# Mixer to attention: the first stacks, a value projection, the last output and its residual moved across a block boundary

### What is the reference?

```python
x = _layernorm(x + _L0_attn_ref(x, ...))        # state-space mixer, 4 heads of 64
x = _layernorm(x + _L0_xattn_ref(x, ctx, ctx, mask, ...))
x = _layernorm(x + _L0_ffn_ref(x, ...))         # 16 experts, 4 chosen, and a shared one

def _L0_xattn_ref(queries, keys, values, mask, Wq, bq, Wk, bk, Wv, bv, Wo, bo):
    q = split_heads(queries @ Wq + bq)          # 16 heads of 8
    k = split_heads(keys @ Wk + bk)
    v = split_heads(values @ Wv + bv)
    scores = jnp.einsum('bhqd,bhkd->bhqk', q, k) / jnp.sqrt(jnp.float32(HD))
    scores = jnp.where(mask, jnp.float32(-1000000000000000.0), scores)
    attn = jax.nn.softmax(scores, axis=-1)
    ctx = jnp.einsum('bhqk,bhkd->bhqd', attn, v)
    return ctx.transpose(0, 2, 1, 3).reshape(b, sq, d) @ Wo + bo
```

### What was edited?

`part_third` is GpSimd's third part, `part_first` and `part_second` are ScalarE's, `part_rest` is VectorE's remainder between them. In the mixer's last group GpSimd makes the thirds of group 0 before its own `inputs_of` sums; SyncE loads all of group 0's stacks there (keys' first half, store of the queries, keys' second half, queries), and group 1's key store goes to the attention block. TensorE projects group 0's values (into bank PG, which is the attention's U0) and makes the last mixer output in the mixer's block, ahead of group 1's query projection. Group 1's values are projected behind the first four score products. VectorE makes y before group 1's `x1T_lo`, and the last residual sum ahead of all maxima. The negative diagonal `neg_i` is made at the start of the kernel. `stack`, `store_parts`, `project` and `mixer_output` are unchanged.

```diff
@@ setup of the mixer, gpsimd
+                pool.memset(a.neg_i[:, :], 0.0).then_inc(s_off, 1)
+                pool.wait_ge(s_off, 2)
+                pool.affine_select(out=a.neg_i[:, :], in_=a.neg_i[:, :], compare_op=ALU.not_equal, fill=MASKED, base=0,
+                                   pattern=[[1, P]], channel_multiplier=-1)
@@ mixer, sync, last group
                     store_parts(sp, a, 0, 0, 1)
-                    store_parts(sp, a, 0, 0, 0)
                     sp.wait_ge(a.ones, 1)
                     sp.wait_ge(a.stored[1].sem[0], a.stored[1].at(0, 0))
+                    stack(sp, a, 0, 0, 1, a.first[1])
+                    store_parts(sp, a, 0, 0, 0)
+                    stack(sp, a, 0, 1, 1, a.first[1])
+                    sp.wait_ge(a.stored[0].sem[0], a.stored[0].at(0, 0))
                     for half in range(2):
-                        stack(sp, a, 0, half, 1, a.first[1])
-                    store_parts(sp, a, 1, 1, 1)
+                        stack(sp, a, 0, half, 0, a.first[0])
@@ mixer, scalar
                     if not left and b == 3:
+                        x1T_hi(act, a, 1, P0)
                         part_second(act, a, 1, 1)
-                        x1T_hi(act, a, 1, P0)
@@ mixer, gpsimd
+                if not left:
+                    part_third(pool, a, 0, 1)
                 inputs_of(g, 2)
                 if left:
                     for b in range(GS - 1):
                         causal(pool, g + 1, b)
                 else:
-                    part_third(pool, a, 0, 1)
+                    part_third(pool, a, 0, 0)
                 inputs_of(g, 3)
...
                 if not left:
-                    part_third(pool, a, 0, 0)
                     normalise(g - 1)
                     part_third(pool, a, 1, 1)
@@ mixer, vector
                         part_rest(dve, a, 1, 1, P1)
-                        x1T_lo(dve, a, 1, P0)
...
                 for k in range(2):
                     dve.scalar_tensor_tensor(y[:, k, :], ...)
+                if not left:
+                    x1T_lo(dve, a, 1, P0)
@@ mixer, tensor
+                if left:
+                    first_scores(g + 1, 1 - par)
+                else:
+                    project_v(pe, t, a, 0, PG)
+                mixer_output(pe, t, g, PO)
                 if not left:
                     pe.wait_ge(a.dve[1].sem, a.dve[1].at(1))
                     project(pe, a, 1, 0, P1)
-                if left:
-                    first_scores(g + 1, 1 - par)
-                    mixer_output(pe, t, g, PO)
@@ attention, sync
-            sp.wait_ge(a.stored[0].sem[0], a.stored[0].at(0, 0))
-            for half in range(2):
-                stack(sp, a, 0, half, 0, a.first[0])
+            store_parts(sp, a, 1, 1, 1)
             store_parts(sp, a, 1, 1, 0)
@@ attention, gpsimd
-            pool.memset(zeros[:, :], 0.0).then_inc(g_init, 1)
-            pool.wait_ge(g_init, 1)
-            pool.affine_select(out=neg_i[:, :], in_=zeros[:, :], ...).then_inc(g_init, 1)
             masks(0, 0, (0, 1))
...
             pool.memset(v_d[:, 1], 0.0).then_inc(g_init, 1)
+            pool.memset(zeros[:, :], 0.0).then_inc(g_init, 1)
@@ attention, vector
             part_rest(dve, a, 1, 0, TT1)
+            dve.wait_ge(t["out_mm"].sem, t["out_mm"].at(NG - 1))
+            dve.wait_ge(t["x_in"].sem[1], t["x_in"].at(NG - 1, 1))
+            residual_sum(dve, NG - 1, PO, t["xres1"][:, :, :], x1_out, t["x1_res"], res)
             first_maxima(0)
             first_maxima(1)
             split_maxima(0, 0)
-            dve.wait_ge(t["out_mm"].sem, t["out_mm"].at(NG - 1))
-            dve.wait_ge(t["x_in"].sem[1], t["x_in"].at(NG - 1, 1))
-            residual_sum(dve, NG - 1, PO, t["xres1"][:, :, :], x1_out, t["x1_res"], res)
             first_maxima(2)
             first_maxima(3)
             split_maxima(0, 1)
...
-            values(0, 0, PF)
+            values(0, 0, U0)
...
-            values(1, 1, U0)
+            values(1, 1, PF)
@@ attention, tensor
-            project_v(0, 0, PF)
-            project_v(1, 1, U0)
             stacked(0, 0, 0)
-            pe.wait_ge(g_init, 2)
             for b in range(2):
                 for p in range(2):
                     first_scores(b, p)
-            mixer_output(pe, t, NG - 1, PO)
+            project_v(pe, t, a, 1, PF)
             max_rows(0, 0, (t["x1_res"].sem, t["x1_res"].at(NG - 1, 0)))
             stacked(0, 0, 1)
```

More of the change, by code:

```diff
@@ L172, in projection_tensors @@
     a.c_hl, a.xT_hl = sb("c_hl", [P, 2, GT], F32R), sb("xT_hl", [P, 2, GT], F32R)
+    a.neg_i = sb("neg_i", [P, P], BF16)
+    a.p_v = sem("v_mm")
     a.part = sb("q_part", [P, 3, GT], BF16), sb("k_part", [P, 3, GT], BF16)
@@ L253, in project, with project_v @@
     mm.then_inc(a.mm[which].sem, 1)
+def project_v(pe, t, a, par, bank):
+    for b in range(GS):
+        mm = pe.matmul(bank[:, b * P:(b + 1) * P], a.cin[:, par, b * P:(b + 1) * P], t["w_v"][:, :], start=True, stop=True)
+    mm.then_inc(a.p_v.sem, 1)
 def store_parts(sp, a, g, par, which):
@@ L918, in _ @@
         def _(pe):
-            for s in (a.p_x, *a.mm):
+            for s in (a.p_x, a.p_v, *a.mm):
                 s.prime(pe)
@@ L1029, in attention @@
         w_v, w_o, b_v, b_o, cin = t["w_v"], t["w_o"], t["b_v"], t["b_o"], a.cin
-        neg_i = sb("neg_i", [P, P], BF16)
+        neg_i = a.neg_i
         zeros = sb("zeros", [P, P])
@@ L1058, in attention @@
         v_split = sem("max_parts", 8)
-        p_v = sem("v_mm")
+        p_v = a.p_v
         p_s, p_t, p_u = sem("score_mm", 4 * GS), sem("scoreT_mm", 4 * GS), sem("pv_mm", GS)
@@ L1103, in group @@
                         stacks(g + 2, par, half)
-            sp.wait_ge(a.stored[0].sem[0], a.stored[0].at(0, 0))
-            for half in range(2):
-                stack(sp, a, 0, half, 0, a.first[0])
+            store_parts(sp, a, 1, 1, 1)
             store_parts(sp, a, 1, 1, 0)
-            sp.wait_ge(g_init, 3)
+            sp.wait_ge(g_init, 1)
             stacks(1, 1, 0)
@@ L1167, in group @@
                     biased(g + 1)
-            pool.memset(zeros[:, :], 0.0).then_inc(g_init, 1)
-            pool.wait_ge(g_init, 1)
-            pool.affine_select(out=neg_i[:, :], in_=zeros[:, :], compare_op=ALU.not_equal, fill=MASKED, base=0,
-                               pattern=[[1, P]], channel_multiplier=-1).then_inc(g_init, 1)
             masks(0, 0, (0, 1))
@@ L1178, in _ @@
             pool.memset(v_d[:, 1], 0.0).then_inc(g_init, 1)
+            pool.memset(zeros[:, :], 0.0).then_inc(g_init, 1)
             pool.memset(ones_s[:, :, :, :], 0.0).then_inc(g_init, 1)
-            pool.wait_ge(g_init, 6)
+            pool.wait_ge(g_init, 5)
             pool.affine_select(out=ones_s[:, :, :, :], in_=ones_s[:, :, :, :], compare_op=ALU.not_equal, fill=1.0, base=0,
@@ L1400, in _ @@
             split_maxima(0, 1)
-            dve.wait_ge(g_init, 4)
-            values(0, 0, PF)
-            dve.wait_ge(g_init, 5)
-            values(1, 1, U0)
+            dve.wait_ge(g_init, 2)
+            values(0, 0, U0)
+            dve.wait_ge(g_init, 3)
+            values(1, 1, PF)
             statistics(dve, NG - 1, t["x1_res"], dve_passed, res, stats, mv)
@@ L1411, in _ @@
         def _(pe):
-            for s in (p_v, p_s, p_t, p_u, p_c, p_mt, p_o, p_b, e.p_x, e.p_l, e.p_c, e.p_u, e.p_w):
+            for s in (p_s, p_t, p_u, p_c, p_mt, p_o, p_b, e.p_x, e.p_l, e.p_c, e.p_u, e.p_w):
                 s.prime(pe)
[L1415 to L1418, removed]
             def x1T(g):
@@ L1436, in values @@
                 pe.wait_ge(v_q.sem, v_q.at(g, 0))
-                project_v(g, par, PF)
+                project_v(pe, t, a, par, PF)
             def stacked(g, par, half):
@@ L1600, in _ @@
             max_rows(0, 1, (a_mt.sem, a_mt.at(0, 0)))
-            pe.wait_ge(g_init, 11)
+            pe.wait_ge(g_init, 10)
             both(0, 0, 0, 4, 0)
```

### Where does the old version spend its time?

How to read it: one execution, slowest core, us unless ns; L and a number is a source line. 1 busy time by engine, 2 the same in 40 slices (tenths; PEclk the granted TensorE clock), 3 DMA queues, 4 the chain that set the end, 5 groups by cost and what they waited for, 6 DMA issues and landing times. The chain is left out here.

```text
span 631.0 us, 17616 instructions
## 1 busy us (share of the span) xinstructions
PE 573.7 (91%) x6280; PEld 480.2 (76%) x6280; DVE 462.6 (73%) x1142; ACT 279.4 (44%) x548; POOL 226.8 (36%) x288
## 2 busy tenths in 40 slices
PE   5769999999999666999999999788999999999994
PEld 5647887887788564787777887667888888888884
DVE  2856777876877558687787788665787787877863
ACT  2355645655664323565575554343233223233220
POOL 4234336426624574325444547732022022021022
PEclk9979999999999967999999999899999999999998
DMA  7122122112211473544545545000010010110000
GB/s 226 58 75 85 40 67 66 55 55 56 66 51 34 116 203 90 141 135 145 165 136 151 142 118 176 7 5 35 2 34 3 32 33 1 33 34 0 18 18 17
DMA packets 43088, 46.14 MB, mean 73 GB/s; under 512 B 5056, under 2 KB 31328, under 8 KB 43024
## 3 DMA queue, kind: packets, MB, share of 16 engines
q1 hardware_dynamic: 41104, 42.57, 23.0%
q0 software_dynamic: 704, 1.92, 1.1%
q10 hardware_dynamic: 1216, 0.79, 0.5%
HBM read 32.48 MB, written 10.94 MB: 69 GB/s over the span
## 5 line engine op out<-in xcount | busy, mean ns | idle before, releaser
L1978 PE MATMUL bank<-xT_hl_c,w_up 128*128 128x512 f32 x432 | 118.1, 409 | 2.4 <-ACTq L67 2.4
L1899 ACT ACTIVATE sg<-bank 128x512 f32<-128x512 f32 x72 | 42.9, 596 | 105.0 <-PE bank L1978 91.4
L1978 PEld LDWEIGHTS bank<-xT_hl_c,w_up 128*128 128x128 f32 x432 | 76.1, 189 | 15.8 <-ACTq L67 2.6
L1206 ACT ACTIVATE prob<-bank 128x512 f32<-128x512 f32 x128 | 69.4, 595 | 42.3 <-PE bank L1459 35.9
L1302 DVE TENSOR_REDUCE nmax<-bank 128x4 f32<-128x512 f32 x112 | 72.0, 685 | 20.9 <-PE bank L1459 19.6
L1994 PEld LDWEIGHTS bank<-w_down,hid 128*128 128x128 f32 x576 | 74.6, 191 | 5.7
L141 POOL TENSOR_TENSOR rstd<-mv,norm_c 128x4 f32<-128x4 f32 x24 | 5.1, 214 | 198.8 <-DVE mv L135 175.8
L1994 PE MATMUL bank<-w_down,hid 128*128 128x128 f32 x576 | 75.6, 275 | 0.0
L1932 DVE TENSOR_TENSOR gu<-sg,bank 128x512 f32<-128x512 f32 x64 | 43.8, 684 | 22.0 <-ACT sg L1899 12.3
L1449 PE MATMUL bank<-neg_i,mask 64*128 64x256 bf16 x512 | 50.9, 277 | 9.6 <-DVE nmax L1310 3.0
L787 POOL TENSOR_TENSOR w_tok<-xg 128x256 f32<-128x256 f32 x32 | 23.7, 742 | 96.5 <-DVE xg L861 96.2
(11 more groups left out here) (220 smaller groups left out, 1184.1 us busy)
## 6 DMA issues: line engine op xcount, KB each, us to landing
rows<-sum_rows_scratch SPq DMA_DIRECT2D x32, 256.0 KB, 3.2
k_stack<-k_scratch SPq DMA_DIRECT2D x32, 128.0 KB, 2.7
q_stack<-q_scratch SPq DMA_DIRECT2D x32, 128.0 KB, 2.8
k_scratch<-k_part SPq DMA_DIRECT2D x16, 192.0 KB, 2.4
q_scratch<-q_part SPq DMA_DIRECT2D x16, 192.0 KB, 2.4
x<-xT_in SPq DMA_DIRECT2D x8, 256.0 KB, 8.4
mask<-mask_in SPq DMA_DIRECT2D x8, 256.0 KB, 3.1
xres<-x_in SPq DMA_DIRECT2D x8, 256.0 KB, 3.7
```

The source lines that it names most:

```text
L1206: act.activation(prob[:, b % 2, ORDER[n], :, :], (TT0, TT1)[n % 2][:, :], ACT.Exp, scale=XD ** -0.5)\
L1899: act.activation(sg[:, k, :], GG[k][:, :], ACT.Silu).then_inc(a_s.sem, 1)
L1978: mm = pe.matmul(bank[:, :], w_up[:, which, a, c, :], xT_hl[par][:, v, :], start=(n == 0), stop=(n == 2))
```

### How fast was the old version?

| | before |
|---|---|
| median of 3 runs | 632.46 us (632.45 to 633.66) |
| profiled execution | 632.69 us, span 631.0 us |
| PE busy | 573.7 us (91%) |
| VectorE busy | 462.6 us (73%) |
| ScalarE / GpSimd busy | 279.4 us / 226.8 us |
| mean granted TensorE clock | 0.975 |
| in 220 to 225 us: PE / DVE / ACT / POOL busy, clock | 1.39 / 0.82 / 1.32 / 1.66 us of 5, 0.52 |
| in 235 to 240 us: PE / DVE / ACT / POOL busy, clock | 2.56 / 4.00 / 1.01 / 1.88 us of 5, 1.00 |
| in 250 to 260 us: PE / DVE / ACT / POOL busy, clock | 10.00 / 7.10 / 7.25 / 3.46 us of 10, 1.00 |

### Faster or slower?

New time over old: 0.9958, so close to no change.

| | after | before, runs beside it |
|---|---|---|
| median, 20 runs each | 631.45 us (629.36 to 634.48) | 634.45 us (632.45 to 637.90) |
| ratio | 0.9958, 95% interval 0.9943 to 0.9973 | |
| profiled execution | 634.02 us, span 632.3 us | 632.69 us, span 631.0 us |
| mean granted TensorE clock in it | 0.964 | 0.975 |
| 220 to 225 us: PE / DVE / ACT / POOL busy, clock | 1.36 / 2.85 / 1.32 / 2.45 us, 0.96 | 1.39 / 0.82 / 1.32 / 1.66 us, 0.52 |

The kernel is 0.42% faster (0.27 to 0.57), which is about 2.7 us of 634.45; the medians themselves lie 3.0 us apart. The three runs of the kernel before with the median of 632.46 us are among its 20. So the traces are used for where things stand at the block boundary, and the times for the total.

A forecast was written before the change was run, and what follows sets the result against it. Latency, a chain of hand-offs between mixer and attention, was taken as the bound. Maxima 1.8 us sooner, transpose 2.5, stacked-maxima loads less: 1.9 us lasting, from 632.46 to 630.5 us, range 629.2 to 632.4.

The forecast's parts named there:

- the first block's end: Mixer block's handover to attention, at 221.58 us before: predicted to end about 1 us later.
- The step on SyncE's queue: Mixer's end: a store needs 4.57 us before its stack may be issued; query landed at about 218.5, loads to about 222.1.
- The step that takes the projections in front of the scores as a price: Attention's start: taking away 3.64 us of projections brings scores at about 224.7 instead of 227.25, maxima 1.8 us sooner.
- The residual: VectorE's last residual sum, moved ahead of the first maxima: the transpose comes 2.5 us sooner, the maxima 1.8 us.
- The step on ScalarE's copy of the context: Before the stacked maxima's loads: the copy waits for a load issued about 1 us later, so these gain less.
- That the lead lasts: Through the attention to the end: 1.9 us in all lasts, because TensorE is full from 250 us on.

### Why the total was right and three of its steps were not

**Forecast and outcome.** 630.5 us were forecast, 1.9 us below 632.46, the median of three runs of the kernel before. Measured were 631.45 us and, against 20 runs beside it (median 634.45), a ratio of 0.9958 (0.9943 to 0.9973), which is 1.7 to 3.6 us. Total and direction held. But the total is in part luck: the first block's end was forecast 2.2 us too late, and a wait of VectorE that took back 3.3 us was not in the sum. The two errors largely cancelled.

**Main cause.** The measured gain is that of the earlier boundary between the mixer's and the attention's block, and a smaller one of the residual sum that no longer stands behind the split of the maxima. The attention block began at 220.41 instead of 221.58 us. GpSimd's train of third part, mask cast and five memsets follows the start of the block at a nearly fixed distance: the third part waits for ScalarE's second part and started 2.93 us behind VectorE's first instruction of the block both before (222.05 to 224.98) and after (220.79 to 223.72). That the diagonal `neg_i` is no longer made ahead of it gained nothing there. VectorE's first cast of the maxima could not finish before the memsets did: it ended at 232.09 against 232.05 us after the change and at 233.19 against 233.16 us before, and 0.03 to 0.04 us behind the last memset in all six profiled executions in which it was a cast. So the end of that cast moved with the boundary, by 1.10 us, and with it the first transpose of the maxima on TensorE, which came 1.83 us sooner. With the earlier boundary alone, projections, output product and residual left in their old places, the transpose came 1.29 us sooner and the kernel took 0.9976 of the time before (0.9953 to 0.9998). With everything but the boundary's part it came 0.59 us sooner and the ratio was 0.9983 (0.9960 to 1.0006).

**The step on SyncE's queue failed: the real wait is shorter.** The prediction took the 4.57 us from the issue of the key store to that of the key stack as what a store needs, used it for the keys and again for the queries, and so had the boundary about 1 us later. In those 4.57 us the same queue also issued the query store, until 215.81, and the key stack followed at 215.91. The real wait for the keys, measured after the change, is 3.30 us. For the queries it is at most 3.51 us (212.75 to 216.26), because the queue was taken by the second half of the key stack until 216.22. The boundary came 1.17 us sooner. The 2.03 us from there to the first product held (2.05, 220.41 to 222.46), so the scores started at 222.46 instead of the 224.7 that were forecast.

**The step that takes the projections in front of the scores as a price failed.** The prediction counted their removal as what the change gains, which the boundary then partly costs. With both projections put back in front of the scores, the scores started 3.06 us later and the transpose of the maxima at the same place, 18.71 against 18.75 us behind the last mixer product. What the scores gained VectorE spent waiting: the cast took 3.68 us beside GpSimd's memsets, against 0.18 us for the same cast later and 0.42 us in the kernel before. With the split's casts written as max(x, x), a two-input instruction, the first of them started at the same time and took 0.19 us, the transpose came 4.15 us sooner, and the ratio to the kernel before went to 0.9925 (0.9901 to 0.9949). In that form the projections did count, 2.77 us at the transpose. The prediction asked when VectorE's maxima start, but not what its next instruction shares with GpSimd. This fits the Trainium skill, "SBUF — State Buffer", section "Who interferes with whom": a cast can enter a mode that uses the port pair shared with GpSimd, where whoever issues first blocks the other fully, while a two-input instruction meets only GpSimd's reads. The 0.19 us beside memsets, which read nothing, agree.

**The residual** was right in sign: moving it from between the rounds of maxima gave about 0.54 us at the transpose (1.83 less the 1.29 with the boundary alone; by the rows of the two kernels 0.73, 1.83 less the 1.10 of the cast's end), against 0.7 us (2.5 less 1.8) forecast. Ahead of the maxima it could cost nothing at the transpose, because the cast waited anyway.

**The step on ScalarE's copy of the context failed too.** The copy was said to stand in front of the loads of the stacked maxima, with a load of its own issued 1 us later, so that they gain less than the transpose. In the changed kernel the copy ended at 235.55 and the loads were issued at 238.14; the load of the context was issued at 231.46 instead of 233.36, sooner and not later. The loads of the stacked maxima came 2.61 us sooner (240.75 to 238.14), more than the transpose's 1.83: from the store of the maxima to their load it took 3.68 us (234.46 to 238.14) instead of 4.56 (236.19 to 240.75), and why is open. The copy became the limit only with the casts as max(x, x): it started at 234.69, after 4.58 us of waiting for its load, and the stack loads were issued at 234.69.

**That the lead lasts** was right: it was 1.83 us at the first transpose and 1.9 us at the 14th and 15th of 16. At the second transpose it was 1.33 us (242.20 to 240.87). From the first transpose to the second round of maxima 1.38 us passed instead of 0.90, with TensorE granted 0.50 of its clock after the change and 1.00 before. Those 0.48 us were back at the first product with the stacked maxima (1.81 us sooner), and what held that product in the kernel before was not isolated.

**What stays open.** At the boundary 1.8 us are accounted for, and the ratio says 1.7 to 3.6. Whether there is more than the 1.8 us can't be told from runs that scatter by 5 us. Part of that scatter goes with the granted clock: of the 58 runs of the kernel before beside the experiments, 11 had a mean clock of 0.975 and a median of 632.44 us, 15 had 0.967 and 634.47 us. Nor do the times separate the kernel with the projections put back (0.9978) from the changed one (0.9958 and, again, 0.9967); there only the traces decide.

### What carries over to other kernels?

A time between two rows of one issuing queue is an upper bound, not a latency: look at what stands between them before using it for a new order. When work is taken from in front of a chain, follow the chain to the next instruction that shares something with another engine's train of work; here one small cast behind a train of memsets took back 3.3 of the 4.35 us by which the maxima started sooner. If such a train can't be moved, another form of the small instruction may pass beside it: max(x, x) for a cast gained another 0.33% here, next to the 0.42% of the whole change, though the intervals of the two ratios still overlap slightly.

### What did the runs show of the hardware?

- A VectorE cast f32 to bf16 of 128x32 elements, 0.18 us alone, took 3.68 us beside four GpSimd memsets and finished 0.04 us behind the last. Three of these memsets started while it waited (229.52, 231.38, 231.52), so it did not get in between two that follow each other closely. The Trainium skill, "SBUF — State Buffer", "Who interferes with whom", has the pair held for the whole instruction by whoever issues first; here the wait covered the rest of the train.
- VectorE's maxima from PSUM were not touched by it: eight took 4.89 us, with GpSimd's memsets beside them from 225.93 on (223.49 to 228.38) and 4.90 us without memsets (from 234.94).
- A two-input VectorE instruction took 0.19 us beside memsets but 1.23 us (235.48) beside GpSimd's two-input subtraction of 235.40 to 236.66, which reads SBUF.
- TensorE in the changed kernel was idle from 219.61 to 222.46 us and from 223.65 to 224.83 us. Its granted clock was 0.96 over 220 to 225 us and 0.50 (1.2 GHz) over every 5 us from 225 to 245 us, so it had fallen before the long idle time of 229.06 to 233.56 us. Eight score products took 0.63 to 0.64 us there against 0.40 us at 1.00. In the kernel before, the same four stretches had 0.80, 0.66, 1.00 and 0.57.
- The last output product, 16 instructions, took 2.05 us in the mixer's block (clock 1.00 over 215 to 220 us), where the change puts it, against 3.22 us in its old place (0.66 over 230 to 235 us).
